# Two small loads moved from SyncE's DMA queue to ScalarE's, ahead of the first weights

## The edit

SyncE issues only its half of the patches ahead of the patch weights. The constants and the vectors are issued by ScalarE, behind its half of the patches and ahead of its first table load. Sizes, destinations and semaphores are the same.

```diff
         @block.sync
         def _(sp):
             sp.dma_start(X[:, PIX // 2:], a["patches"][:, PIX // 2:]).then_inc(s_x[1], 16)
-            sp.dma_start(cst[:, :], a["consts"]).then_inc(s_vec, 16)
-            sp.dma_start(vec[:, :], a["vec"]).then_inc(s_vec, 16)
...
         @block.scalar
         def _(act):
             act.dma_start(X[:, 0:PIX // 2], a["patches"][:, 0:PIX // 2]).then_inc(s_x[0], 16)
+            act.dma_start(cst[:, :], a["consts"]).then_inc(s_vec, 16)
+            act.dma_start(vec[:, :], a["vec"]).then_inc(s_vec, 16)
```

## The program it belongs to

```python
x = x.reshape(B, h * w, P1 * P2 * c)          # patches: 16 x 64 x 768
x = _layernorm(x, ln1_g, ln1_b)               # gains and biases: in vec
x = jnp.einsum('bnd,de->bne', x, W) + b       # W 768 x 192: "tok", the patch weights; b in vec
x = _layernorm(x, ln2_g, ln2_b)
# ... attention, T5 layers, experts, all on these tokens
```

## Where the time went without the edit

| | us |
|---|---|
| median of 3 runs | 294.32 (294.19 to 294.47) |
| span of the profiled execution, slowest core (core 6) | 292.4 |
| spans of the eight cores | 287.6 to 292.4 |
| TensorE busy | 271.6 (93%) |
| patch weights, issue to landing | 7.5 |

### One profiled run, no edit

One profiled execution on the slowest core, in us unless ns is written; L12 is line 12 of the kernel. 1 busy time (PEld: TensorE's weight loads), 2 busy tenths in 40 slices (PEclk: granted clock), 3 DMA queues, 4 the chain that ended last, 5 costly groups with the idle time before them and its releaser, 6 DMA issues.

```text
span 292.4 us, 7072 instructions; the slowest of 8 cores (287.6 to 292.4 us)
## 1 busy us (share of the span) xinstructions
PE 271.6 (93%) x2598; PEld 235.3 (80%) x2598; DVE 115.6 (40%) x301; ACT 99.7 (34%) x303; POOL 62.3 (21%) x82
## 2 busy tenths in 40 slices
PE   7899998999798999999799989899998978999996
PEld 7788984988498999988499849899998835898674
DVE  2336368335844212214823494521221275152421
ACT  2234138322834232402732364323231503303450
POOL 7101125021510322201511151032224020000020
PEclk9999999899999999999979999999999995558999
DMA  6999989897516299894507550529200000000000
GB/s 132 286 261 245 286 287 305 270 243 209 197 11 235 69 236 278 224 298 168 186 6 242 179 200 30 165 44 300 90 3 2 0 0 2 2 2 0 1 2 16
DMA packets 26033, 41.77 MB, mean 143 GB/s; under 512 B 11848, under 2 KB 18184, under 8 KB 26000
## 3 DMA queue, kind: packets, MB, share of 16 engines
q1 hardware_dynamic: 25856, 41.13, 47.6%
q10 hardware_dynamic: 144, 0.20, 0.2%
HBM read 41.22 MB, written 0.10 MB: 141 GB/s over the span
## 4 chain that ended last, share of the span: by engine, by line
PE 78%; DVE 10%; issue 5%; DMA 3%; ACT 2%; POOL 1%; SPq 0%; DVEq 0%; ACTq 0%; POOLq 0%
PE bank L1179 76%; DMA ring<-in_weights 3%; DVE kz L997 2%; DVE big L946 2%; ACT big L706 1%; PE bank L1382 1%; DVE sm L962 1%; DVE big L1004 1%; DVE bias L1110 1%; DVE v L1021 1%; POOL big L551 1%; DVE mx L953 1%; DVE sm L963 0%; ACT big L701 0%; PE bank L1606 0%
## 5 line engine op out<-in xcount | busy, mean ns | idle before, releaser
L1179 PE MATMUL bank<-big,ring 128*128 128x130 f32 (+1 forms) x640 | 67.8, 280 | 0.4 <-issue 0.2
L1179 PEld LDWEIGHTS bank<-big,ring 128*128 128x128 f32 (+1 forms) x640 | 60.4, 170 | 6.3 <-issue 4.1
L1179 PE MATMUL bank<-xn,ring 128*128 128x130 f32 (+1 forms) x384 | 35.2, 278 | 0.0
L1179 PEld LDWEIGHTS bank<-xn,ring 128*128 128x128 f32 (+1 forms) x384 | 33.4, 189 | 1.0
L576 POOL TENSOR_TENSOR big<-big 128x390 f32<-128x390 f32 x16 | 17.6, 1118 | 60.8 <-ACT big L767 31.8
L1179 PE MATMUL bank<-ug,ring 128*128 128x130 f32 (+1 forms) x288 | 28.7, 282 | 0.5 <-DVE ug L939 0.5
L1071 DVE TENSOR_TENSOR big<-big 128x390 f32<-128x390 f32 x16 | 12.1, 768 | 42.5 <-ACT big L767 35.7
L1179 PEld LDWEIGHTS bank<-ug,ring 128*128 128x128 f32 (+1 forms) x288 | 25.7, 189 | 2.5 <-issue 1.5
L767 ACT ACTIVATE big<-bank 128x390 f32<-128x390 f32 x32 | 13.7, 502 | 36.6 <-PE bank L1179 36.6
L1179 PE MATMUL bank<-big,v 128*128 128x130 f32 (+2 forms) x192 | 21.0, 342 | 1.4 <-DVE big L1004 1.4
L1179 PEld LDWEIGHTS bank<-big,v 128*128 128x128 f32 (+2 forms) x192 | 17.9, 197 | 2.1 <-issue 1.8
(11 more groups left out here) (190 smaller groups left out, 351.3 us busy)
## 6 DMA issues: line engine op xcount, KB each, us to landing
ring<-in_weights SPq DMA_DIRECT2D x55, 576.0 KB, 6.3
ring<-in_weights SPq DMA_DIRECT2D x16, 384.0 KB, 6.6
ring<-in_weights SPq DMA_DIRECT2D x1, 480.0 KB, 7.7
ring<-in_weights SPq DMA_DIRECT2D x1, 292.0 KB, 3.0
big<-in_patches SPq DMA_DIRECT2D x1, 192.0 KB, 3.6
big<-in_patches ACTq DMA_DIRECT2D x1, 192.0 KB, 3.8
ring<-in_weights SPq DMA_DIRECT2D x4, 48.0 KB, 6.1
ring<-in_weights SPq DMA_DIRECT2D x3, 64.0 KB, 6.1
```

Of the source, the lines that this page charges most:

```text
L1179: return pe.matmul(dst, lhs, rhs, start=start, stop=stop)
```

## A guess before measuring

The prediction took the chain of waits up to the patch weights' landing at 9.94 us as the bound on the first 10 us. Its sum was -0.9 us, written as 294.3 - 0.8 = 293.5 us, range 292.8 to 294.6 us.

## Measured

Run time went up by 1.0%.

The kernel after took 297.53 us (median of 7 runs, 296.26 to 300.29) against 294.39 us for the kernel before beside it: ratio 1.0104, 95% interval 1.0069 to 1.0140, so 3.1 us slower. Measured again later, beside the kernel before once more, it gave 1.0072 (1.0044 to 1.0101). The profiled execution took 297.63 us; its slowest core is core 1, with a span of 296.1 us.

A forecast was written before the change was run, and what follows sets the result against it.

The forecast's parts named there:

- The patch weights come earlier: First 10 us: two issues, 0.93 us with gaps, leave the path ahead of the patch weights, which land 0.9 us earlier.
- The vectors by a fair share at about 8.0 us: Start of kernel: vectors share engines with the weights, landing about 8.0 instead of 6.5 us; turns of patches slip 0.2 us.
- small packets taking turns with large ones: Slower case: vectors' small packets alternate with the weights' large ones, landing near 11 us; kernel 295.1 us; slower by over 0.2%: 0.12.
- The path behind the vectors: With vectors near 11 us, the turns, the writing and the last matmuls end near 13.4 instead of 12.6 us; kernel 295.1 us.
- The clock: No term for half clock near the start; only a stretch near 250 us was named.
- All of it reaches the end: After the first 10 us: all of the -0.9 us reaches the end, as TensorE is over nine tenths busy.
- The stretch at half clock near 250 us: Near 250 us: a different stretch at half clock could hide either result; no size given.

## Looking back

### Why the prediction was wrong

The kernel became 3.1 us slower, and the main cause is that the vectors, moved to ScalarE's queue, lose against the patch weights that now stand in SyncE's queue at the same time: they land at 10.7 us instead of 6.7 us on the mean of the cores, and TensorE can't transpose the patches, ready since 7.7 us on that mean, before. With the patch weights held back until constants and vectors were there, the same issues from ScalarE's queue landed at 6.0 us; with the patch weights in four transfers of quarter rows, at 8.5 us, and the kernel was level with the one before (ratio 1.0022, 0.9992 to 1.0053).

- **The patch weights come earlier: right.** The prediction took 0.93 us of issues out from ahead of them and expected them 0.9 us earlier. They were issued at 1.50 instead of 2.44 us and landed at 9.1 us instead of 9.8 us on the mean of the cores, 0.7 us earlier. It was worth nothing, as nobody waited for them any more. (The prediction's sum has a slip of 0.1 us: it took 0.8 and not its 0.9 us off 294.3.)
- **The vectors by a fair share at about 8.0 us: the step that failed.** It divided the bytes evenly between the two queues. By an even split of bytes, 304 KB of constants and vectors are through when 304 KB of the patch weights and the patches' 384 KB are; the engines had moved that much by 7.1 us on the mean of the cores. But the vectors landed at 10.7 us, 1.6 us after all 576 KB of the patch weights (9.1 us). The share went by rows: on one core (6), of the 128 rows of each transfer, 78 of the constants and 103 of the patch weights had begun at 7.0 us, 40 and 65 a microsecond before; then vectors went along with the buckets, the next transfer behind the patch weights, 111 rows and 115 at 9.0 us. The prediction had named this case, small packets taking turns with large ones, as the way to the other side, with 0.12 for slower. All transfers together had moved 1.8 MB per core by 10 us before, and 1.8 and 1.9 MB in the two traces of the kernel after.
- **How long a turn is.** The first row of the constants began 0.4 us after the first of the patch weights on that core, where eight rows of weights, the share of one of 16 engines, take 1.42 us at 178 ns each. Of the 219 rows of constants that began on the eight cores within a microsecond of the first, 127 are followed by another one 222 to 232 ns later, about the time of one row of weights and one of constants (178 and 56 ns); windows as wide at other distances up to 1 us catch 27 to 76 of them, save that at twice the distance, 451 to 461 ns, with 91. Both findings fit turns of one row, and not of eight. The Trainium skill, page "DMA: Bandwidth & Descriptors", section "Queues, rings and completion order", has each DMA engine go round the queues that have work, packet by packet, with some 9 to 17 descriptors typical of a packet. That the queues take turns agrees with this trace; a group of nine or more doesn't, and for these transfers the measured rows decide.
- **The path behind the vectors: too short.** For vectors at 11 us the prediction had the matmuls end at 13.4 us and the kernel at 295.1 us. On the core with the earliest vectors, at 9.95 us and at full clock, the transposes start 0.2 us later, the sum 1.22 us after these, and it takes 2.23 us: its end is at 13.64 us, 3.7 us behind the vectors, not 2.4. The prediction let only the last products follow the written patches. Here the writing ended at 12.20 us (11.15 + 1.05), and 1.44 us of the sum came behind it.
- **The clock: missed.** It was set at nothing near the start. After a wait of 2.2 to 4.3 us for the vectors five cores ran at 1.2 GHz for some us, and the sum took up to 3.85 instead of 2.23 us. On the three cores at full clock the statistics start 1.55 us later than on the same cores before; on the other five 3.67 us later, of which 0.6 us is that their vectors came 0.6 us later still. So by this estimate the half clock delays those five by about 1.5 us each (3.67 - 1.55 - 0.6). Whether this reaches the final time in full stays open: with a longer warm-up, which kept the full clock on all cores, the kernel took 1.0094 and 1.0108 times as long as the one before, without it 1.0104 and 1.0072 times.
- **All of it reaches the end: right for what comes before the statistics on the patch sum, as far as the means tell.** From the statistics on, the cores took 278.1 us after and 277.7 us before. About 0.4 us of the 3.3 us in the mean span arises there and has no cause shown. The stretch at half clock near 250 us, named as what might hide the result, is in both kernels: from 200 us on the mean granted clock was 0.91 in both.

The size: 1.55 us by the later vectors at full clock, 0.4 us by the still later ones on five cores (0.6 x 5/8), 0.95 us by half clock (1.5 x 5/8) make the 2.9 us that the statistics start later. When the same kernel was measured again and only one core fell to half clock, they started 1.6 us later than in the trace of the kernel before, and the ratio was 1.0072. These parts are differences of single traces; the order of size is theirs, the hundredths are not.

### What to carry to other kernels

Here a second issuing queue saved 0.93 us of issues ahead of the weights and moved hardly more bytes in the first 10 us (1.8 and 1.9 MB per core, against 1.8). Before a small load that work waits for is put there, look at what the first queue will then move at the same moment, and count rows rather than bytes. Small rows beside small rows did little harm: with the constants alone moved, both loads were there at 7.0 us instead of 6.7. Small rows beside 4.6 KB rows arrived 4.0 us late. And a load with two waiters on different sides of the chain needs both priced: here 0.7 us was gained for the weights, behind the transposes, and 4.0 us lost for the vectors, ahead of them.

### What was not expected of the hardware

- The queue with the fewer bytes ended last: 304 KB behind ScalarE's patches at 10.7 us, 576 KB behind SyncE's at 9.1 us, both queues having been started within 0.01 us of each other. Rows of 1288 bytes and rows of 4608 bytes advanced at the same number per microsecond.
- Two transfers that count up one semaphore can't be told apart by its counts. With the constants alone moved, the 16th of 32 counts came at 5.5 us on the mean of the cores, and the last row of the constants ended only at 6.5 us.
- Equal waits did not bring equal clocks. In the kernel after, core 5 waited 2.2 us and fell to half clock, core 0 waited 3.0 us and did not; when it was measured again one core of eight fell, after 2.0 us, and cores that waited up to 2.6 us did not. With the patch weights held back it was three of eight, after waits behind the transposes.
